# Splitting GpSimd's product with C in halves, moving a scaling from VectorE to ScalarE, and a new issue order in a fused token-mixing, Mamba and expert kernel

**Profile.** The page is one execution under the profiler, slowest core; times in us unless marked ns, Lnnn a source line. Parts: engine busy times, 40 slices in busy tenths (PEclk is TensorE's granted clock), DMA queues, the critical chain, the costliest instruction groups (busy, mean ns, idle before and its releaser), DMA issues. The chain is left out here.

```text
span 1709.6 us, 24171 instructions
## 1 busy us (share of the span) xinstructions
PE 1531.2 (90%) x8696; PEld 1078.4 (63%) x8696; DVE 1369.0 (80%) x2117; ACT 1097.9 (64%) x1727; POOL 855.6 (50%) x490
## 2 busy tenths in 40 slices
PE   6476789999989999899989999999989999789989
PEld 4243456666766666666766666666766676567767
DVE  5999779897999779897899779997999779864232
ACT  1783288665976489665986389665976388653342
POOL 0196237562665437562676427562675427662121
PEclk7798899899989999899999999899989999999999
DMA  7231016450463315550463316550463306540000
GB/s 271 85 110 55 16 24 139 102 107 21 93 142 77 70 31 128 115 107 21 91 145 81 66 28 134 113 107 21 93 142 74 67 20 136 117 100 10 1 1 10
DMA packets 46148, 139.62 MB, mean 82 GB/s; under 512 B 5690, under 2 KB 26684, under 8 KB 45900
## 3 DMA queue, kind: packets, MB, share of 16 engines
q0 software_dynamic: 16128, 88.09, 26.1%
q1 hardware_dynamic: 29900, 49.99, 9.4%
HBM read 46.44 MB, written 3.54 MB: 29 GB/s over the span
## 5 line engine op out<-in xcount | busy, mean ns | idle before, releaser
L440 PE MATMUL YP<-W,HH 128*128 128x256 f16 (+1 forms) x3840 | 628.4, 315 | 7.3 <-POOL HH L1168 5.5
L440 PEld LDWEIGHTS YP<-W,HH 128*128 128x128 f16 (+1 forms) x3840 | 509.5, 135 | 98.1 <-POOL HH L1168 12.0
L440 PE MATMUL HP<-ZNT,W 128*128 128x384 f16 x3072 | 552.6, 332 | 11.4 <-ACT HF L738 9.5
L1129 POOL TENSOR_TENSOR ST<-ST,CB 128x1536 f32<-128x1536 f32 x128 | 449.4, 3511 | 94.9 <-DVE ST L939 94.3
L939 DVE TENSOR_TENSOR_SCAN ST<-DA,MP 128x768 f32<-128x768 f32 x256 | 448.1, 1751 | 19.8 <-ACT DA L712 5.1
L1168 POOL TENSOR_TENSOR HH<-HF,HH 128x768 f16<-128x768 f32 x128 | 218.0, 1730 | 461.1 <-DVE HF L1011 461.1
L440 PEld LDWEIGHTS HP<-ZNT,W 128*128 128x128 f16 x3072 | 301.2, 99 | 227.1 <-issue 29.9
L712 ACT ACTIVATE DA<-DEL,CHAN 128x383 f32<-128x383 f32 x512 | 270.7, 602 | 51.3 <-DVE ST L939 50.5
L926 DVE TENSOR_TENSOR MP<-DU,MP 128x768 f32<-128x768 f32 x256 | 245.1, 957 | 15.6 <-PE MP L440 3.6
L738 ACT ACTIVATE HH<-HP,UNSCALE 128x384 f32<-128x384 f32 x256 | 142.6, 578 | 169.5 <-PE HP L440 88.0
L1058 DVE SCALAR_TENSOR_TENSOR Z<-YP,COMB,Z 128x256 f32<-128x256 f32 x384 | 166.9, 475 | 82.1 <-PE YP L440 81.3
(11 more groups left out here) (205 smaller groups left out, 1330.2 us busy)
## 6 DMA issues: line engine op xcount, KB each, us to landing
U<-ST POOLq DMA_DIRECT2D x112, 768.0 KB, 6.2
CB<-rows_c SPq DMA_DIRECT2D x128, 192.0 KB, 3.1
HH<-in_w SPq DMA_DIRECT2D x24, 512.0 KB, 4.7
out_h<-Z SPq DMA_DIRECT2D x8, 384.0 KB, 2.5
X<-in_x SPq DMA_DIRECT2D x8, 256.0 KB, 3.5
W<-in_w SPq DMA_DIRECT2D x4, 512.0 KB, 9.3
H<-in_txt SPq DMA_DIRECT2D x8, 128.0 KB, 3.6
WIN<-in_w_in SPq DMA_DIRECT2D x1, 1024.0 KB, 6.8
```

Source lines behind the costliest of these rows:

```text
L440: return nc.tensor.matmul(out_, lhsT, rhs, start=(k == 0), stop=(k == n - 1))
L1129: g.tensor_tensor(ST[:, s % RING], ST[:, s % RING], CB[:, n % CBS, :].unsqueeze(1).to_broadcast([P, M, T]), ALU.mult).then_inc(hc_made, 1)
```

**Old kernel.**

| what | value |
|---|---|
| time, median of 3 runs | 1713.05 us (1712.67 to 1720.95) |
| profiled execution: its own time | 1711.41 us |
| profiled execution: span of the core | 1709.6 us |
| granted TensorE clock, mean | 0.953 |
| TensorE busy | 1531.2 us (90%) |
| VectorE busy | 1369.0 us (80%) |
| ScalarE busy | 1097.9 us (64%) |
| GpSimd busy | 855.6 us (50%) |

**Task.**

```python
# token mixing of 256 image tokens, then 128 text tokens are appended
h = jnp.concatenate([_L0_tok_ref(x, ...), txt], axis=1)
h = h + _L0_attn_ref(_layernorm(h), ...)     # Mamba, 512 channels, 16 states
h = h + _L0_ffn_ref(_layernorm(h), ...)      # 8 experts, two rounds

# Mamba, for each token in turn
dA = jnp.exp(d[..., None] * A)
h = h * dA + (d * u)[..., None] * b[:, None, :]
y = jnp.einsum('bds,bs->bd', h, c)

# experts, for each of two rounds
h = jax.nn.silu(jnp.einsum('td,efd->tef', x, w1))
y = jnp.einsum('tef,edf->ted', h, w2)
z = z + jnp.einsum('ted,te->td', y, combine)
```

**Change tried.**

`c_times` is issued twice per state, once for each half of the channels, and each half waits only for the scan of that half; the counts that other engines wait for (`hc_made`) are doubled. `h_scale` moves from VectorE to ScalarE, as an activation of kind Copy with the same scale. All order tables are new: in the periodic part the first scans of an item (states 0 to 3 where it was state 0) and their products stand in the period before; the sets of SiLU and Exp on ScalarE are interleaved in other places; in the start the lower parts of the weights w1 and w2 (`w1_low`, `w2_low`) come later on GpSimd.

```diff
 c_load:
-                        sp.wait_ge(hc_made, n - CBS + 1)
+                        sp.wait_ge(hc_made, 2 * (n - CBS + 1))
 y_add:
-                        pe.wait_ge(hc_made, n)
+                        pe.wait_ge(hc_made, 2 * n)
 ScalarE:
+                elif stage == "h_scale":
+                    n, half = k
+                    own = slice(2 * half, 2 * half + 2)
+                    act.wait_ge(hi_made, NX * i + n + half + 1)
+                    a.activation(HF[:, own, :], HF[:, own, :], ACT.Copy, scale=HSCALE[:, 0:1]).then_inc(h_scaled, 1)
 VectorE:
-                elif stage == "h_scale":
-                    n, half = k
-                    own = slice(2 * half, 2 * half + 2)
-                    dve.wait_ge(hi_made, NX * i + n + half + 1)
-                    v.tensor_scalar(HF[:, own, :], HF[:, own, :], HSCALE[:, 0:1], None, ALU.mult).then_inc(h_scaled, 1)
 GpSimd:
                 elif stage == "c_times":
-                    s, = k
+                    s, half = k
                     n = S * i + s
-                    pool.wait_ge(scanned, 2 * n + 2)
+                    own = slice(HM * half, HM * (half + 1))
+                    pool.wait_ge(scanned, 2 * n + half + 1)
                     pool.wait_ge(c_in[n % CBS], 16 * (n // CBS + 1))
-                    g.tensor_tensor(ST[:, s % RING], ST[:, s % RING], CB[:, n % CBS, :].unsqueeze(1).to_broadcast([P, M, T]),
-                                    ALU.mult).then_inc(hc_made, 1)
+                    g.tensor_tensor(ST[:, s % RING, own], ST[:, s % RING, own],
+                                    CB[:, n % CBS, :].unsqueeze(1).to_broadcast([P, HM, T]), ALU.mult).then_inc(hc_made, 1)
                 elif stage == "sum":
-                    pool.wait_ge(hc_made, S * i + s + 1)
+                    pool.wait_ge(hc_made, 2 * (S * i + s + 1))
```

One stretch of the tables, VectorE's period, before and after (the other engines' tables are redone in the same way):

```diff
     "DVE": """
-        h_scale.2.1-- add.0.2-- add.1.0-- db.1.0- scan.1.0- db.1.1- add.1.1-- add.1.2-- scan.1.1- db.2.0-
-        scan.2.0- db.2.1- add.2.0-- scan.2.1- add.2.1-- db.3.0- scan.3.0- h_scale.4.0-- db.3.1- scan.3.1-
-        h_scale.4.1-- add.2.2-- add.3.0-- db.4.0- scan.4.0- db.4.1- add.3.1-- add.3.2-- scan.4.1- db.5.0-
...
-        add.14.2-- add.15.0-- add.15.1-- add.15.2-- db.0.0 shift.0- h_scale.0.1- weigh.0- add.0.0- add.0.1-
-        scan.0.0 h_scale.2.0- db.0.1 scan.0.1
+        add.2.0-- db.4.0- scan.4.0- add.2.1-- db.4.1- add.2.2-- scan.4.1- db.5.0- scan.5.0- add.3.0-- db.5.1-
+        add.3.1-- scan.5.1- add.3.2-- add.4.0-- add.4.1-- db.6.0- scan.6.0- db.6.1- scan.6.1- add.4.2-- db.7.0-
+        scan.7.0- add.5.0-- add.5.1-- db.7.1- add.5.2-- scan.7.1- db.8.0- scan.8.0- add.6.0-- db.8.1- add.6.1--
...
+        scan.0.1 db.1.0 scan.1.0 db.1.1 scan.1.1 weigh.0- add.0.0- add.0.1- db.2.0 scan.2.0 db.2.1 scan.2.1
+        db.3.0 add.0.2- add.1.0- add.1.1- scan.3.0 db.3.1 add.1.2- scan.3.1
```

More of the change, by code:

```diff
@@ L53 @@
     "SP": """
[L54 to L59, removed]
+        w1_load.0 w2_plain.1 w1_load.1 w1_load.2 w2_plain.3 x_load+ w1_load.3 w1_load.4 w1_load.5 w1_load.6
+        w1_load.7 w2_load.0 w2_load.2 w1_again.0 c_rows w2_load.4 w2_load.6 c_load.0 w1_again.1 c_load.1
+        w1_again.2 w2_plain.5 w1_again.3 c_load.2 c_load.3 c_load.4 c_load.5 txt_load+ w1_again.4 w1_again.5
+        c_load.6 w1_again.6 c_load.7 w1_again.7 c_load.8 c_load.9 c_load.10 c_load.11 x_load++ c_load.12
+        c_load.13 c_load.14 w2_again.0 c_load.15 w2_again.2 w2_plain.7 w2_again.4 w2_again.6 c_rows+ c_load.0+
+        c_load.1+ c_load.2+ c_load.3+ c_load.4+
     """,
@@ L62 @@
         project.0 project.1 project.2 project.3 mix.0 mix.1 turn_mixed mix_out turn_x2.0 turn_x2.1 widen_x.0
[L63 to L70, removed]
+        widen_x.1 widen_x.2 widen_x.3 dbc delta.0 delta.1 delta.2 delta.3 widen_z.0 cast.0 widen_z.1 cast.1
+        widen_z.2 y_add.0 cast.2 widen_z.3 y_add.1 cast.3 y_add.2 cast.4 project.0+ y_add.3 y_add.4 cast.5
@@ new lines @@
+        project.1+ project.2+ project.3+ cast.6 y_add.5 mix.0+ cast.7 mix.1+ turn_mixed+ mix_out+ y_add.6 cast.8
+        y_add.7 y_add.8 cast.9 turn_x2.0+ turn_x2.1+ y_add.9 cast.10 y_add.10 cast.11 y_add.11 cast.12 cast.13
+        y_add.12 y_add.13 cast.14 y_add.14 cast.15 y_add.15 widen_x.0+ widen_x.1+ y_add.16 widen_x.2+ widen_x.3+
+        mamba_out.0 mamba_out.1 dbc+ mamba_out.2 delta.0+ delta.1+ delta.2+ delta.3+ widen_z.0+ widen_z.1+
+        turn_z.0.0 turn_z.0.1 turn_z.0.2 up.0.0 logits.0 cast.0+ up.0.1 cast.1+ widen_z.2+ up.1.0 up.1.1 up.2.0
@@ L71 @@
+        up.2.1 down.0.0 cast.2+ down.0.1 down.0.2 down.1.0 down.1.1 cast.3+ down.1.2 up.3.0 down.2.0 up.3.1
+        down.2.1
     """,
     "ACT": """
[L73 to L80, removed]
+        tok_exp.0 tok_exp.1 tok_exp.2 tok_exp.3 ew_exp ytt x2t.0 x2t.1 tap.0 tap.1 tap.2 u.0 u.1 tap.3 u.2 u.3
@@ new lines @@
+        a_prep dt abs.0 abs.1 abs.2 abs.3 ex sz.0 ln w1_split.0 sz.1 decay.0 decay.1 y_init sz.2 decay.2
+        w1_split.1 w1_split.2 decay.3 sz.3 decay.4 decay.5 tok_exp.0+ tok_exp.1+ w1_split.3 tok_exp.2+ decay.6
+        tok_exp.3+ decay.7 w1_split.4 decay.8 w1_split.5 ytt+ decay.9 x2t.0+ decay.10 decay.11 decay.12 decay.13
+        x2t.1+ w1_split.6 decay.14 decay.15 w1_split.7 tap.0+ tap.1+ tap.2+ u.0+ tap.3+ w2_split.0 u.1+ u.2+
+        u.3+ w2_split.2 w2_split.4 dt+ w2_split.6 abs.0+ abs.1+ abs.2+ abs.3+ ex+ ln+ sz.0+ decay.0+ high.0
@@ L81 @@
+        decay.1+ silu.0.0 y_init+ silu.0.1 hi.0.0 silu.0.2 sz.1+ silu.0.3 h_scale.0.0 silu.1.0 silu.1.1 silu.1.2
+        silu.1.3 hi.0.1 silu.2.0 h_scale.0.1 silu.2.1 lg_exp.0 decay.2+ silu.2.2 hi.2.0 silu.2.3 sz.2+ hi.2.1
+        h_scale.2.0 h_scale.2.1 decay.3+ silu.3.0 silu.3.1 decay.4+
     """,
     "DVE": """
-        mask tok_kv.0 tok_kv.1 tok_kv.2 tok_kv.3 pick tok_y.0 tok_y.1 w1_max.0 w1_max.1 w1_max.2 tok_stats
-        tok_norm w1_max.3 tok_x2 w1_max.4 w1_max.5 w1_max.6 w1_max.7 conv.0 conv.1 conv.2 conv.3 w2_max.0
@@ L85 @@
-        w2_max.2 w2_max.4 w1_top bc xb.0 xb.1 xb.2 xb.3 w2_max.6 ope del w1_scale w2_top db.0.0 scan.0.0 db.0.1
+        tok_kv.0 mask tok_kv.1 tok_kv.2 tok_kv.3 tok_y.0 tok_y.1 w1_max.0 w1_max.1 pick w1_max.2 tok_stats
+        tok_norm w1_max.3 tok_x2 w1_max.4 w1_max.5 w1_max.6 conv.0 conv.1 conv.2 w2_max.0 conv.3 w2_max.2
+        w1_max.7 w1_top bc xb.0 w1_scale xb.1 w2_max.4 xb.2 xb.3 ope w2_max.6 del db.0.0 w2_top scan.0.0 db.0.1
         w2_scale scan.0.1 db.1.0 scan.1.0 db.1.1 scan.1.1 db.2.0 scan.2.0 db.2.1 scan.2.1 db.3.0 scan.3.0 db.3.1
-        scan.3.1 db.4.0 scan.4.0 db.4.1 scan.4.1 db.5.0 scan.5.0 db.5.1 scan.5.1 db.6.0 scan.6.0 db.6.1 scan.6.1
@@ L88 @@
[L88 to L92, removed]
@@ L93 @@
-        zn.0.1 zn.0.2 xb.1+ xb.2+ z xb.3+ low.0 shift.0 ope+ weigh.0 del+ h_scale.0.0 h_scale.0.1 db.0.0+
-        add.0.0 add.0.1 scan.0.0+ db.0.1+ scan.0.1+ h_scale.2.0
+        scan.3.1 db.4.0 scan.4.0 db.4.1 scan.4.1 tok_kv.0+ tok_kv.1+ db.5.0 scan.5.0 tok_kv.2+ db.5.1 scan.5.1
+        db.6.0 tok_kv.3+ scan.6.0 db.6.1 tok_y.0+ scan.6.1 tok_y.1+ db.7.0 scan.7.0 db.7.1 scan.7.1 tok_stats+
+        tok_norm+ db.8.0 scan.8.0 db.8.1 tok_x2+ scan.8.1 db.9.0 scan.9.0 db.9.1 scan.9.1 db.10.0 scan.10.0
@@ new lines @@
+        db.10.1 scan.10.1 db.11.0 scan.11.0 db.11.1 scan.11.1 db.12.0 scan.12.0 db.12.1 scan.12.1 db.13.0
+        scan.13.0 db.13.1 scan.13.1 db.14.0 scan.14.0 db.14.1 scan.14.1 db.15.0 scan.15.0 db.15.1 scan.15.1
+        conv.0+ conv.1+ finish.0 finish.1 conv.2+ conv.3+ out_stats.0 out_stats.1 bc+ xb.0+ out_stats.2 xb.1+
+        out_norm xb.2+ xb.3+ ope+ del+ zn.0.0 zn.0.1 zn.0.2 low.0 z db.0.0+ scan.0.0+ db.0.1+ scan.0.1+ db.1.0+
+        scan.1.0+ db.1.1+ shift.0 scan.1.1+ weigh.0 db.2.0+ scan.2.0+ add.0.0 add.0.1 add.0.2 add.1.0 db.2.1+
@@ L95 @@
+        add.1.1 scan.2.1+ db.3.0+ scan.3.0+ add.1.2 db.3.1+ scan.3.1+
     """,
     "POOL": """
[L97 to L100, removed]
+        pow1 pow2 w1_scale w2_scale c_times.0.0 w1_low.0 c_times.0.1 c_times.1.0 w1_low.1 c_times.1.1 beta
@@ new lines @@
+        c_times.2.0 c_times.2.1 c_times.3.0 c_times.3.1 c_times.4.0 w1_low.2 c_times.4.1 c_times.5.0 c_times.5.1
+        w1_low.3 c_times.6.0 c_times.6.1 w1_low.4 c_times.7.0 c_times.7.1 pow1+ pow2+ c_times.8.0 c_times.8.1
+        c_times.9.0 c_times.9.1 c_times.10.0 c_times.10.1 c_times.11.0 c_times.11.1 w1_low.5 c_times.12.0
+        c_times.12.1 c_times.13.0 c_times.13.1 c_times.14.0 c_times.14.1 c_times.15.0 c_times.15.1 w1_low.6
+        w1_low.7 beta+ w2_low.0 w2_low.2 w2_low.4 w2_low.6 pow3 pow4 c_times.0.0+ low_h.0.0 c_times.0.1+
@@ L101 @@
+        low_h.0.1 sum.0+ c_times.1.0+ c_times.1.1+ sum.1+ low_h.2.0 c_times.2.0+ low_h.2.1 c_times.2.1+ sum.2+
+        c_times.3.0+
     """,
@@ L104 @@
     "SP": """
-        c_load.2- c_load.3- c_load.4- c_load.5- c_load.6- c_load.7- c_load.8- c_load.9- c_load.10- txt_load
-        c_load.11- c_load.12- x_load+ c_load.13- c_load.14- c_load.15- c_rows c_load.0 c_load.1 store--
```

(83 more changed lines are left out.)

**Effect.** New time over old: 1.0286, so slower.

| | before | after |
|---|---|---|
| time, median | 1712.86 us | 1763.28 us (1761.85 to 1766.10) |
| ratio to before, 95% interval | 1 | 1.0286 (1.0259 to 1.0314) |
| first store issued | 421.8 us | 449.0 us |
| from the first store to the last, per item | (1706.6 - 421.8) / 7 = 183.5 us | (1761.3 - 449.0) / 7 = 187.5 us |
| TensorE busy | 1531.2 us | 1560.8 us |

The changed kernel is 50 us slower by the medians. The stores of the two profiled executions, which lie 55 us apart, split the loss in two: 27 us are lost up to the first store, and 4.0 us in each of the seven items behind it.

What follows compares the result with a forecast made beforehand. The prediction took TensorE to set the pace, 187.7 of 200 us busy once the first item is through. Half of 44 us of its waits on VectorE comes back: 1713 - 22 = 1691 us, range 1660 to 1715.

Steps and rivals of the forecast that it cites:

- VectorE falls from 87% to 80% busy: Middle of the kernel: moving the scaling takes 96.7 us, 12.1 us per item, off VectorE, so TensorE's inputs come sooner.
- half of TensorE's waits on VectorE come back, 44 us halved to 22: Where two items overlap, 1,150 us: TensorE's three largest waits ending on VectorE total 44 us; 22 us are won.
- halving the product costs next to nothing: GpSimd's product with C, 3,511 ns, becomes two of about 1.75 us; the first can start 1.75 us earlier.
- ScalarE has room: ScalarE takes 128 scalings, about 120 us more, and rises from 69% to about 77% busy, with room left.
- the prediction's strongest counter-case: ScalarE's queue delays SiLU: 128 scalings each hold TensorE a third of 0.94 us, 40 us lost, about 1731 us; slower: 0.14.
- the start stays as it is: Start and tail of the kernel: both left unchanged in the forecast, the tail being almost all TensorE work.

**Why the prediction was wrong.**

The prediction was 1691 us; 1763.3 us came.

**The main cause.** The new order puts the router's first comparison on VectorE beside GpSimd's product with C. The comparison has both inputs in SBUF and stands still until GpSimd is through: 3,290 ns on average where it took 208 ns before, two in each item. With GpSimd's products for those states held back until the routing weights were made, and nothing else changed, the kernel took 1736.5 us instead of 1763.3: this one collision is 26.7 of the 50.4 us. Two more causes are measured, and the three do not add up, as each depends on the order around it. With the scaling alone moved to ScalarE, in the old order, the kernel took 1749.1 us, and with the halved product besides 1747.3 us, both without the collision (no comparison over 210 ns). The new order of the start cost 12 to 19 us. The new order of the middle is no cause by itself: behind the new start the old one took 1766.2 us, and the new one 1763.3 with the collision and 1736.5 without it.

**Step: VectorE falls from 87% to 80% busy.** It fell to 84%. The 96.7 us of scaling left, but VectorE's total busy time fell by 19.8 us only (1369.0 to 1349.2). The router's first comparison took 49 us more; the next item's normalization (three instructions of 128x256, SBUF to SBUF) went from 11.5 to 22.8 us over the eight items. The rest is spread over smaller groups, of which some became shorter. The prediction took each duration from the old trace as a property of the instruction. The trace had the warning: the scaling's mean was 766 ns, with a median of 616 and a maximum of 2,865 ns, in 128 equal instructions, and 595 for the shortest.

**Step: half of TensorE's waits on VectorE come back, 44 us halved to 22.** The three waits that this was read from did shrink: from 400 to 1200 us those for the products with B, the key-value products and the gating fell from 14.9 + 11.2 + 4.4 = 30.5 us to 11.7 + 0 + 1.1 = 12.8 us. But other waits for VectorE grew by more, those for ZN from 1.2 to 13.0 us, for Z from 3.3 to 9.8, and for the layer-norm output to 6.3; together TensorE's waits for VectorE rose from 37.8 to 44.5 us. So what failed is the step from these three waits to the time: shortening them freed nothing, as TensorE then waited elsewhere. The per-item time rose by 4.0 us; with the router freed it was 184.6 us, still not below the 183.5 of before.

**Step: halving the product costs next to nothing.** The estimate of 1.75 us a half was low, 1,942 ns came, but the larger error was to read an earlier begin as harmless. With the split alone, old order and scaling still on VectorE, the kernel took 1733.4 us: GpSimd began 0.37 us ahead of a scaling that then took 3.94 us. With the halves begun as late as the whole product had, it took 1721.1 us. In the new order, where no scaling is left on VectorE, halving did not hurt: with the whole product in the place of each second half the kernel took 1778.8 us.

**Step: ScalarE has room.** By its busy share it had (69%, afterwards 75%), but it works in order. With the scaling moved alone, in the old order, the kernel took 1749.1 us. In 1,000 us of the middle TensorE was 22.6 us less busy: its waits for SiLU rose from 3.5 to 18.9 us, and those for VectorE's products with B from 18.6 to 26.0, while VectorE's scans waited 38.1 us for decays instead of 2.2. Late SiLU is the prediction's strongest counter-case, and in the old order it came as the larger part, though not at its price: 15.4 us per 1,000 are, as an estimate from these waits, 2.9 us per item or 0.18 us for each of its 16 scalings, where a third of 0.94 us had been assumed. In the changed kernel it was smaller: TensorE's waits for SiLU were 11.6 us per 1,000 against 3.5 before, 1.5 us per item. The new tables also repaired the decays (5.6 us), and paid with the collision.

**Step: the start stays as it is.** The first store came 27.2 us later. Up to it TensorE was busy 348.5 us with 1,481 matmuls at a mean granted clock of 0.84; before it was 329.1 us with 1,489 matmuls at 0.90. So with nearly as many matmuls TensorE's busy time grew by 19.4 us, and its idle time by 7.8. Behind the first store the mean clock was 0.97 in both. With the old start order put ahead of the new order it was 331.2 us at 0.88. Whether the lower clock delayed the start or followed from the later work of the other engines, no run separates. That kernel took 1751.3 us and stored first at 432.7 us, 12 us less in all than the changed one, with intervals that just overlap; between two kernels with both moves and the old order of the middle, the new start order made 19 us (1766.2 against 1747.3 us). With only the router freed the first store came at 441.1 us. The old start and the freed router were not tried together, so how far they add up is open; nor was the scaling put back on VectorE within the new order.

The Trainium skill, "SBUF — State Buffer", section "Who interferes with whom", states a rule that fits this: VectorE and GpSimd share one pair of SBUF ports; a VectorE instruction with two SBUF inputs contends for it with a GpSimd instruction that reads SBUF, and so does one in a two-port mode, where whoever issues first has the pair for the whole instruction. The traces agree on who is held up: the comparison (two SBUF inputs) is, while the product with B, which has one input in PSUM, took 957 ns before and 958 after. The scaling has one SBUF input and was held up too (3.94 us); by the rule it would then run in a two-port mode, which no run here shows. The section has the pair held for one instruction; here the measurement differs, as the comparison and the scaling both stood through two GpSimd instructions in a row (3.81 and 3.94 us against 3.88 for the two).

**What to carry to other kernels.**

When work moves between VectorE and GpSimd, or one of them is made to begin sooner, ask of every VectorE instruction that reads and writes only SBUF what GpSimd does at that moment; a mean or a maximum far above the shortest of equal instructions is the sign to look for (mean 3,290 ns and shortest 209 for the comparison, 766 and 595 for the scaling before the change). Put small VectorE steps that others depend on where GpSimd is idle, and if need be let GpSimd wait: holding GpSimd back two times in an item, by 3.0 us in the place that the trace was read at, won 27 us here. A busy share of 70% says nothing about an engine that works in order: what counts is which instruction now stands behind the one that was moved.

**What was not expected of the hardware.**

A 48-element comparison took up to 4,489 ns against 208 ns undisturbed. VectorE did not get in between two GpSimd instructions that follow each other at once: cutting a GpSimd instruction in two adjacent halves gave it no earlier chance (3.94 us for a scaling of 0.59 us, beside two halves of 3.88 us together). And the scaling of 768 float32 elements, 595 ns undisturbed on VectorE, took 917 to 940 ns on ScalarE whatever ran beside it, and 593 to 3,956 ns on VectorE.
